# Output products in four groups of one tile, with down, residual and the last gate and up products moved forward, in a pipelined mixture-and-scan stage

## What was changed

The products of `outputs` are made and added tile by tile, in four groups with a bank each instead of two groups of two tiles: one in half state 29, two in 30 and one in 31, where two tiles each were in 30 and 31. `add_o` works on one tile of 256 columns, two tiles in half state 0 and two in 1 (before: two tiles each in 1 and 2). Gate and up pair 8 moves from half state 17 to 16, pair 9 from 19 to 18, with `silu` and `hide`; the sixth and seventh weight products (`comb`) stand ahead of the second step-size product in the list. Down products start in 21 instead of 22, residual products in 25 instead of 26, the transposes of the middle norm in 29 instead of 30, and what reads them moves as far. The number of multiplications is the same.

```diff
--- before.py
+++ after.py
@@ -824,10 +824,11 @@
                          ("g", 5), ("up", 5), ("fT", 1), ("g", 6), ("up", 6), ("comb", 0),
                          ("low",), ("comb", 1), ("logits", 1), ("g", 7), ("up", 7), ("comb", 2),
                          ("CT",), ("comb", 3), ("ranks",), ("g", 8), ("up", 8), ("comb", 4), ("dt", 0), ("comb", 5),
-                         ("g", 9), ("up", 9), ("dt", 1), ("comb", 6), ("comb", 7), ("dt", 2), ("dt", 3)]
+                         ("g", 9), ("up", 9), ("comb", 6), ("comb", 7), ("dt", 1), ("dt", 2), ("dt", 3)]
                       + [("down", i) for i in range(NT)]
-                      + [("res", j) for j in range(NB)] + [("mxT", 0), ("mxT", 1), ("o", 0), ("o", 1)], ahead=1)
-        early = [("o", 0), ("o", 1)]
+                      + [("res", j) for j in range(NB)]
+                      + [("mxT", 0), ("mxT", 1)] + [("o", i) for i in range(NT)], ahead=1)
+        early = [("o", i) for i in range(NT)]
 
         def states(n):
             return [("h", n, i) for i in range(NT)]
@@ -1020,10 +1021,10 @@
                             next_gate_up(t, j)
                     if b and n == 8:
                         store_b(t - 1, 1 - r)
-                    if a and n == 13 and more(t):
+                    if a and n == 12 and more(t):
                         sp.wait_ge(pt.ready, pt.done(t, "down", NT - 1))
                         load_gated(t + 1)
-                    if a and n == 14:
+                    if a and n == 13:
                         store_x2(t)
                     if s and n == 15:
                         if b:
@@ -1137,7 +1138,7 @@
                         scatter(t - 3, n - 9)
                     if b and n in (10, 12):
                         softplus_low(t - 1, (n - 10) // 2)
-                    if a and n == 13:
+                    if a and n == 12:
                         rstd(m, t)
                     if d and n == N - 1:
                         pool.wait_ge(scattered, 16 * 2 * NT * (t - 2))
@@ -1279,12 +1280,12 @@
                 nc.vector.tensor_tensor(parts[0:E0, :], parts_rest[0:E0, :], parts[0:E0, :], ALU.subtract)\
                     .then_inc(comb_parts, 1)
 
-            def add_o(seq, k):
-                if k == 0:
+            def add_o(seq, i):
+                if i == 0:
                     dve.wait_ge(x_in, 16 * (seq + 1))
-                dve.wait_ge(pt.ready, pt.done(seq - 1, "o", k))
-                tiles = f0_x[:, 2 * k:2 * k + 2, :].rearrange("p i e -> p (i e)")
-                nc.vector.tensor_tensor(tiles, pt.psum("o", k)[:, :], tiles, ALU.add).then_inc(pt.free("o", k), 1)
+                dve.wait_ge(pt.ready, pt.done(seq - 1, "o", i))
+                nc.vector.tensor_tensor(f0_x[:, i, :], pt.psum("o", i)[:, 0:E], f0_x[:, i, :], ALU.add)\
+                    .then_inc(pt.free("o", i), 1)
 
             def add_down(seq, i):
                 dve.wait_ge(pt.ready, pt.done(seq, "down", i))
@@ -1299,8 +1300,8 @@
                 nc.vector.tensor_tensor(tiles, pt.psum("out", k)[:, :], tiles, ALU.add).then_inc(pt.free("out", k), 1)
 
             def enter_statistics(seq):
-                for k in range(2):
-                    pt.wait_read(dve, seq - 1, "o", k)
+                for i in range(NT):
+                    pt.wait_read(dve, seq - 1, "o", i)
                 statistics(f0, seq)
 
             def middle_statistics(seq):
@@ -1405,27 +1406,26 @@
                 s1 = Steps(dve, f1_step, STEPS_F1, t - 3)
 
                 def first_mixture(at):
-                    if at == 1:
-                        add_o(t, 0)
-                    if at == 2:
-                        add_o(t, 1)
+                    if at in (0, 1):
+                        add_o(t, 2 * at)
+                        add_o(t, 2 * at + 1)
                     if at == 3:
                         enter_statistics(t)
                     if at == 8:
                         rank(r0, t, 0, s0)
-                    for j in {8: (0,), 9: (1,), 10: (2,), 11: (3,), 12: (4,), 13: (5,), 14: (6,), 16: (7,), 18: (8,),
-                              20: (9,)}.get(at, ()):
+                    for j in {8: (0,), 9: (1,), 10: (2,), 11: (3,), 12: (4,), 13: (5,), 14: (6,), 16: (7,), 17: (8,),
+                              19: (9,)}.get(at, ()):
                         hide(t, j, d)
                     if at == 10:
                         weigh(r0, t, s0)
                     if at == 12:
                         split_comb(t, s0, b)
                         s0.close()
-                    for j in {14: (0,), 15: (1,), 16: (2,), 17: (3,), 18: (4,), 19: (5,), 21: (6, 7)}.get(at, ()):
+                    for j in {14: (0,), 15: (1,), 16: (2,), 17: (3,), 18: (4,), 19: (5,), 20: (6, 7)}.get(at, ()):
                         weigh_hidden(t, j)
-                    for i in {23: (0,), 24: (1,), 25: (2,), 26: (3,)}.get(at, ()):
+                    for i in {22: (0,), 23: (1,), 24: (2,), 25: (3,)}.get(at, ()):
                         add_down(t, i)
-                    if at == 26:
+                    if at == 25:
                         middle_statistics(t)
 
                 def scan_inputs(at):
@@ -1591,15 +1591,15 @@
                             copy_T(f0.xT, t, "xT", k)
                     if at == 9:
                         exp_gap(r0, t)
-                    for j in {7: (0,), 8: (1,), 9: (2,), 10: (3,), 11: (4,), 12: (5,), 13: (6,), 15: (7,), 17: (8,),
-                              19: (9,)}.get(at, ()):
+                    for j in {7: (0,), 8: (1,), 9: (2,), 10: (3,), 11: (4,), 12: (5,), 13: (6,), 15: (7,), 16: (8,),
+                              18: (9,)}.get(at, ()):
                         silu(t, j)
                     if at == 11:
                         round_comb(t)
-                    if at == 28:
+                    if at == 27:
                         pt.wait_read(act, t, "up", H0 - 1)
                         normalise(m, t)
-                    if at == 31:
+                    if at == 30:
                         for k in range(KE):
                             copy_T(m_xT[r], t, "mxT", k)
 
@@ -1640,7 +1640,7 @@
                         softplus_log(t - 1, 1)
 
                 def gates(at):
-                    if at == 29:
+                    if at == 28:
                         if b:
                             act.wait_ge(dt_done, 2 * t)
                         for j in range(NB):
@@ -1722,16 +1722,14 @@
                                             ident[:, :], start=True, stop=True)
                 last.then_inc(pt.ready, 1)
 
-            def outputs(t, k):
-                if k == 0:
+            def outputs(t, i):
+                if i == 0:
                     pe.wait_ge(gated_in, 16 * (t + 2))
-                pe.wait_ge(pt.free("o", k), pt.before(t, "o", k))
-                for i in (2 * k, 2 * k + 1):
-                    out = pt.psum("o", k)[:, i % 2 * E:(i % 2 + 1) * E]
-                    for g in range(NCG):
-                        nc.tensor.matmul(out, f0_h[:, g, i * P:(i + 1) * P], o_w[:, g, :], start=(g == 0), stop=False)
-                    last = nc.tensor.matmul(out, one_row[:, :], o_b[:, :], start=False, stop=True)
-                last.then_inc(pt.ready, 1)
+                pe.wait_ge(pt.free("o", i), pt.before(t, "o", i))
+                out = pt.psum("o", i)[:, 0:E]
+                for g in range(NCG):
+                    nc.tensor.matmul(out, f0_h[:, g, i * P:(i + 1) * P], o_w[:, g, :], start=(g == 0), stop=False)
+                nc.tensor.matmul(out, one_row[:, :], o_b[:, :], start=False, stop=True).then_inc(pt.ready, 1)
 
             def gate_up(t, j):
                 r = j % RING_G
@@ -1889,31 +1887,27 @@
                         run(b, ("CT",), weights_C, t)
                         combs(3)
                         run(d, ("ranks",), ranks, t)
+                        gate_ups(8)
                     if at == 17:
-                        gate_ups(8)
                         combs(4)
                     if at == 18:
                         run(b, ("dt", 0), step_size, t, 0)
                         combs(5)
+                        gate_ups(9)
                     if at == 19:
-                        gate_ups(9)
+                        combs(6, 7)
                         run(b, ("dt", 1), step_size, t, 1)
-                    if at == 20:
-                        combs(6, 7)
-                        run(b, ("dt", 2), step_size, t, 2)
-                    if at == 22:
-                        run(b, ("dt", 3), step_size, t, 3)
-                        run(a, ("down", 0), down, t, 0)
-                    if 23 <= at < 26:
-                        run(a, ("down", at - 22), down, t, at - 22)
-                    if 26 <= at < 30:
-                        run(s, ("res", at - 26), residual, t, r, at - 26)
-                    if at == 30:
+                    if at in (20, 21):
+                        run(b, ("dt", at - 18), step_size, t, at - 18)
```

(14 more changed lines are left out.)

## The program it belongs to

```python
# layer 1, its last product (the Toeplitz part is stored as "gated")
out = u * out
return out @ o_w + o_b
# layer 2, mixture of 16 routed and 2 shared experts
gs = jnp.einsum('td,ndm->tnm', flat, wg_s)
us = jnp.einsum('td,ndm->tnm', flat, wu_s)
out = jnp.einsum('tnm,nmd->td', jax.nn.silu(gs) * us, wd_s)
...
g = jnp.einsum('td,edm->tem', flat, wg_r)
u = jnp.einsum('td,edm->tem', flat, wu_r)
h = jax.nn.silu(g) * u
h = h * comb[:, :, None]
out = out + jnp.einsum('tem,emd->td', h, wd_r)
# layer 3, selective scan with 16 states
x_and_res = x @ W_in
xc, res = (x_and_res[..., :di], x_and_res[..., di:])
...
dt = jax.nn.softplus(dt_r @ W_dt + b_dt)
dA = jnp.exp(jnp.einsum('bld,dn->bldn', dt, A))
...
    h = dA_t * h + dBx_t
    y = jnp.einsum('bdn,bn->bd', h, C_t)
...
y = y * jax.nn.silu(res)
out = y @ W_out
```

## Baseline

| | |
|---|---|
| median of 3 runs | 4733.09 us (4729.91 to 4734.56) |
| profiled execution: own time, span | 4727.06 us, 4725.3 us |
| TensorE (PE) busy | 3922.8 us, 83% |
| VectorE (DVE) busy | 3165.2 us, 67% |
| ScalarE (ACT) busy | 2565.2 us, 54% |
| GpSimd (POOL) busy | 2130.0 us, 45% |
| granted clock of TensorE, mean | 0.886 |
| scan, L1360, mean of one | 1205 ns, x1024 |
| accumulation, L1373, mean of one | 736 ns, x960 |
| decay, L1573, mean of one | 689 ns, x1024 |
| silu, L1580, and copy of the C weights, L1533, one of each | 0.60 us, 0.20 us |
| VectorE idle ahead of the scans that start at 2601.01, 2652.95 and 2661.64 us | 1.23, 1.30 and 2.10 us |

### One profiled run, no edit

One profiled execution on the slowest core, in us unless ns is written; L12 is line 12 of the kernel. 1 busy time (PEld: TensorE's weight loads), 2 busy tenths in 40 slices (PEclk: granted clock), 3 DMA queues, 4 the chain that ended last, 5 costly groups with the idle time before them and its releaser, 6 DMA issues. The chain is left out here.

```text
span 4725.3 us, 67105 instructions
## 1 busy us (share of the span) xinstructions
PE 3922.8 (83%) x21236; PEld 2715.7 (57%) x21236; DVE 3165.2 (67%) x5066; ACT 2565.2 (54%) x3411; POOL 2130.0 (45%) x1344
## 2 busy tenths in 40 slices
PE   5899999778888888888887888888888866479998
PEld 5776666344455455555554545555546444368887
DVE  6444444323988889888889898888888989611111
ACT  3877677414756556656566566565565644223222
POOL 2000000002456465564554655645646557468786
PEclk8999999889888888988988889888888866689999
DMA  3566567741122122221221122212212111068886
GB/s 108 130 170 168 163 169 194 227 135 54 48 66 65 50 61 61 61 57 54 70 61 54 57 65 59 57 52 70 63 52 61 41 41 43 27 190 218 221 222 166
DMA packets 320358, 464.51 MB, mean 98 GB/s; under 512 B 32505, under 2 KB 200570, under 8 KB 309610
## 3 DMA queue, kind: packets, MB, share of 16 engines
q1 hardware_dynamic: 278314, 340.14, 25.2%
q0 software_dynamic: 41664, 119.73, 9.6%
HBM read 364.32 MB, written 106.73 MB: 100 GB/s over the span
## 5 line engine op out<-in xcount | busy, mean ns | idle before, releaser
L1098 POOL TENSOR_TENSOR m_dBx<-dtx,m_B 128x1024 f32<-128x1024 f32 x512 | 1207.0, 2361 | 1224.2 <-DVE m_h L1360 1223.5
L1573 ACT ACTIVATE bank<-m_dt,A 128x512 f32<-128x512 f32 x1024 | 696.1, 689 | 1019.1 <-DVE m_h L1360 1016.5
L1360 DVE TENSOR_TENSOR_SCAN m_h<-bank,m_dBx 128x512 f32<-128x512 f32 x1024 | 1192.0, 1205 | 61.5 <-ACT bank L1573 40.4
L1808 PE MATMUL bank<-ident,m_h 128*128 128x128 f32 x4096 | 681.8, 318 | 267.2 <-DVE m_acc L1373 247.7
L1808 PEld LDWEIGHTS bank<-ident,m_h 128*128 128x128 f32 x4096 | 552.8, 164 | 510.7 <-DVE m_h L1360 180.9
L1373 DVE SCALAR_TENSOR_TENSOR m_acc<-bank,m_CT,m_acc 128x512 f32<-128x512 f32 x960 | 667.5, 736 | 226.8 <-PE bank L1808 224.6
L1702 PE MATMUL bank<-f_xT,gu_w 128*128 128x512 f32 x1280 | 635.1, 643 | 3.7 <-issue 2.0
L1702 PEld LDWEIGHTS bank<-f_xT,gu_w 128*128 128x128 f32 x1280 | 259.0, 214 | 277.6 <-issue 266.4
L592 PE MATMUL t_bank<-t_T,t_V 128*16 128x128 f32 (+3 forms) x6144 | 398.6, 280 | 0.0
L1052 POOL MEMSET half<- 128x4 f32 x1 | 0.1, 102 | 817.9 <-issue 817.9
L592 PEld LDWEIGHTS t_bank<-t_T,t_V 128*16 128x16 f32 (+3 forms) x6144 | 314.7, 118 | 83.7 <-issue 78.9
(11 more groups left out here) (220 smaller groups left out, 5937.2 us busy)
## 6 DMA issues: line engine op xcount, KB each, us to landing
m_B<-b_rows SPq DMA_DIRECT2D x256, 256.0 KB, 3.3
t_T<-pad_coefficients SPq DMA_DIRECT2D x192, 304.0 KB, 3.7
gu_w<-in_gu_w SPq DMA_DIRECT2D x160, 256.0 KB, 3.9
convolved<-t_result SPq DMA_DIRECT2D x96, 256.0 KB, 2.4
t_conv<-convolved SPq DMA_DIRECT2D x96, 256.0 KB, 3.9
gated<-t_gated SPq DMA_DIRECT2D x96, 256.0 KB, 3.7
f_h<-gated SPq DMA_DIRECT2D x16, 1536.0 KB, 9.6
out<-f_x SPq DMA_DIRECT2D x32, 512.0 KB, 4.2
```

The costliest lines, as they stand in the source:

```text
L1098: nc.gpsimd.tensor_tensor(m_dBx[:, part, :], dtx[:, part, :], m_B[:, n % 2, :].unsqueeze(1).to_broadcast([P, HALF, L]), ALU.mult)\
L1360: nc.vector.tensor_tensor_scan(m_h[n % 2][:, j, :], decay_bank[k % RING_A][:, :], m_dBx[:, j, :], 0.0, ALU.mult, ALU.add).then_inc(scanned, 1)
L1573: nc.scalar.activation(decay_bank[k % RING_A][:, :], m_dt[r][:, j, :], ACT.Exp, scale=A[:, j, n:n + 1])\
L1808: last = nc.tensor.transpose(ph.psum("h", n, i)[:, j * P:(j + 1) * P], m_h[n % 2][:, j, i * P:(i + 1) * P], ident[:, :])
```

## A guess before measuring

VectorE was taken to set the pace, with accumulations waiting for TensorE's transposes. 7 us idle against about 5 us gained made 2 us slower in each of 14 turns: 4733 + 28 = 4761, predicted 4760 us, range 4706 to 4808.

## On the chip

Slower: a run takes 2.8% more time than it did.

| | before | changed |
|---|---|---|
| median, same chip | 4731.5 us (4723.0 to 4734.6, 4 runs) | 4860.96 us (4854.88 to 4861.76, 4 runs) |
| ratio | | 1.0284, 95% interval 1.0272 to 1.0296 |
| profiled execution, span | 4725.3 us | 4858.6 us |

The change makes the kernel 2.8% slower, about 129 us. The forecast was 4760 us, with a range to 4808 us: the direction is right, the size is missed by 100 us.

A forecast was written before the change was run, and what follows sets the result against it.

The forecast's parts named there:

- 7 us lost: Half state 17: pair 8's chain takes about 9 us against 2.25 us of VectorE scans, leaving VectorE 7 us idle.
- 5 us gained a turn: Whole turn: regrouped outputs about 3 us less, earlier last gate and up pair 2.2 us less, about 5 us in all.
- the up product takes the bank of the C weights: Half state 17: up product 8 needs the bank ScalarE copies out only behind silu 8, which waits for the gate product.
- 1.8 to 2.4 us on the gate product: Pair 8's chain on TensorE: gate product takes 1.8 to 2.4 us, and the up product the same.
- The first transposes, put at 0.6 us: End of pair 8's chain on TensorE: a first transpose after the up product takes 0.6 us.
- 3 at the outputs: End of a turn: four output tiles spread over three half states as one, two, one cost about 3 us less.
- 2.2 at pair 9: Last gate and up pair, a half state earlier: waits of 1.75 and 1.23 us become about 0.8, 2.2 us less.
- Down and residual products only shift: Down and residual products, started earlier: they only shift, with no gain or cost counted.
- The prediction's case for the other side: Pair 8's chain hides half its 7 us, boundary gives 4: turn gains 2 us, 4705 us; faster by over 0.2%: 0.22.

## Looking back

### Why the size was wrong: two products in the pair's chain ran at half the clock, and the gains did not come

**The main cause.** The forecast was 7 us lost and 5 us gained a turn, so 2 us slower in each of 14 turns, 4760 us; the kernel took 4861 us, 129 us more than before. Gate and up pair 8 was moved ahead of the transposes of half state 17, and this is the whole of the 129 us. With that one move undone the changed kernel took 4715.5 us, 0.2% less than the kernel before on the same chip; with that move alone the kernel before took 4887.4 us. In the changed kernel VectorE idles 10.2 us a turn, on average over these 14 turns, ahead of an accumulation that had no idle time before, 145 us over the execution.

**The mechanism was forecast.** The prediction said that the up product takes the bank of the C weights, that ScalarE empties this bank only behind silu 8 and two decays, and that VectorE waits for the transposes behind the pair. The trace of the changed kernel shows this chain step by step: gate product 3.55 us, table load 1.28, silu 0.60, table load 1.28, decays 1.30, copy 0.20, up product 3.78, transposes. With ScalarE's copy moved ahead of silu 8, the pause of 4.80 us in TensorE went and the kernel took 4741.3 us, so that the wait for the bank, with what it does to the up product, costs 115 to 120 us.

By the Trainium skill, ScalarE: Activation LUTs, What ACT_TABLE_LOAD costs, a load takes about 1283 ns, which the trace confirms with 1.28 us. The page adds a drain and comes to 2.66 us for each switch; here the silu starts 1.30 us after its load began and the next load 0.61 us after the silu began, so the measured chain has no such drain, and the measurement decides.

**The term that was mis-sized.** The prediction put 1.8 to 2.4 us on the gate product and as much on the up product, and 7 us idle on the whole. They took 3.55 and 3.78 us, and VectorE idled 10.91 us in the turn whose gate product starts at 2836.56. The upper figure, 2.4 us, is half of the pair of before, 4.87 us; but that pair was not uniform: its first products ran at half rate and its last ones at full rate. A pair of eight instructions that ran at a granted clock of 1.00 throughout, at 2755.35 in the trace of before, took 3.60 us, so 1.8 us is the time of four at full rate, and 4.87 us leave about 3.1 us for the gate product (an estimate). The first transposes, put at 0.6 us, took 1.0 us up to the start of the accumulation. Windows of TensorE (busy time, granted clock, share of the DMA engines, GB/s), before around the same pair one turn later, where it took 4.48 us, and then changed:

```profile
2760.00:2764.40 4.40, 0.98 (x8) 1.00 0.26 67
2764.40:2768.00 3.60, 3.54 (x13) 0.53 0.02 5
2768.00:2772.00 4.00, 4.00 (x16) 0.99 0.13 47
```

```profile
2836.00:2840.00 4.00, 3.64 (x6) 0.57 0.02 4
2840.00:2845.00 5.00, 0.20 (x2) 0.82 0.15 52
2845.00:2849.00 4.00, 4.00 (x7) 0.50 0.00 0
```

The idle time of TensorE in the changed kernel, in two parts:

```profile
2840.10:2843.10 3.00, 0.01 (x1) 1.00 0.14 51
2843.10:2844.90 1.80, 0.00 (x0) 0.51 0.19 61
```

Before, one wait of 3.5 us stands ahead of the transposes and the pair; the granted clock is 0.53 over the next 3.6 us and 0.99 after that, so the up product runs at full rate, about 1.8 us. In the changed kernel the gate product runs at 0.57. Then TensorE idles for ScalarE; the clock is back at 1.00 from 2840.1 to 2843.1, while there is nothing to run, and falls again to 0.50, which is 1.2 of 2.4 GHz, before the up product starts and for all of its 3.8 us. So the wait in the middle of the chain made the up product longer as well; with the copy moved ahead, and no such wait, both products together took 5.40 us. The surplus over the forecast is 3.2 us a turn on average (10.2 against 7), some 45 us in 14 turns. By the Trainium skill, TensorE: Matmul & The Clock Gate, Part 1: The HAM clock gate, the array's clock is halved when the engine has been idle and comes back when it has been busy; these rows agree: 0.57 after an idle time of 3.1 us, 1.00 after the gate product, 0.50 after 4.80 us idle.

**The gains that did not come.** The prediction took off 5 us a turn: 3 at the outputs and 2.2 at pair 9. The trace of the changed kernel has 0.7 us over all half states but 17 (a turn grew by 10.1 us and half state 17 by 10.8, means of eleven turns), and with pair 8 put back the whole rest of the change is worth 6 us, where 5 us a turn would be 70.

- Pair 9 a half state earlier was to take 2.2 us out of two waits, 1.75 and 1.23 us. Both waits are gone in every kernel with this move. But with pair 8 put back a new one stands ahead of the accumulation of half state 19, 3.1 us on average, as pair 9 is now ahead of transposes too, and half states 18 to 21 take 22.0 us against 21.9 before: nothing is gained. In the changed kernel this wait is only 0.3 us and the stretch is 2.9 us shorter, so the gain there shows only beside the long wait at half state 17, and pair 9 alone does not make it.

- The down products start earlier, and the waits ahead of the accumulations beside them are still there. In the changed kernel these two are 4.74 and 1.21 us:

```profile
2880.42 1.41 DVE L1374 SCALAR_TENSOR_TENSOR m_acc<-bank,m_CT,m_acc 128x512 f32<-128x512 f32 x2 [4.74 <-PE bank L1806]
...
2885.62 1.41 DVE L1374 SCALAR_TENSOR_TENSOR m_acc<-bank,m_CT,m_acc 128x512 f32<-128x512 f32 x2 [1.21 <-PE bank L1806]
```

  On average they are 3.4 and 1.2 us, against 2.9 and 1.2 us before in half states 23 and 26. TensorE is the slower engine in that stretch: a tile of down products and the transposes start 5.2 us apart (2880.57 and 2885.76), VectorE's half state takes 3.9 us where it waits for nothing. But this is only 0.5 of the 2.2 us by which half states 22 to 27 became longer.

- "Down and residual products only shift" was wrong, and it is the larger part of the 2.2 us, about 1.8. GpSimd's norm statistics moved with them, and its next state input now runs beside VectorE's addition for the second half of the step sizes, in half state 27. The maximum ahead of it (L1350, L1351) and this addition (L1352, L1353), before and then changed, and then GpSimd in the changed kernel:

```profile
2825.32 2.31 DVE L1350 TENSOR_TENSOR m_xc<-m_xc,f_x 128x1024 f32<-128x1024 f32 x1
2827.66 1.22 DVE L1352 TENSOR_TENSOR m_dt<-m_dt,m_xc 128x1024 f32<-128x1024 f32 x1
```

```profile
2906.81 1.70 DVE L1351 TENSOR_TENSOR m_xc<-m_xc,f_x 128x1024 f32<-128x1024 f32 x1
2908.55 3.26 DVE L1353 TENSOR_TENSOR m_dt<-m_dt,m_xc 128x1024 f32<-128x1024 f32 x1
```

```profile
2905.07 5.64 POOL L1099 TENSOR_TENSOR m_dBx<-dtx,m_B 128x1024 f32<-128x1024 f32 x2
```

  The same addition takes 3.26 us where it took 1.22; its mean over 15 turns rose from 1.23 to 2.98 us, 26 us in all, in every kernel with this move, and it stayed at 1.23 us where pair 8 alone was moved. The maximum ahead of it won back a part (2.45 to 1.99 us). With pair 8 put back, the maxima and additions of half states 22 to 27 together take 2.8 us a turn more than before, and the waits there 2.5 us less: the one eats up the other, and the stretch takes 35.1 us as before. The trace shows the overlap; that the move of the statistics alone makes it was not tried. By the Trainium skill, SBUF — State Buffer, Who interferes with whom, a VectorE instruction with two SBUF inputs contends with a GpSimd instruction that reads SBUF, and the later one waits; the trace agrees: GpSimd's two products take 5.64 us, where the mean of one is 2.38 us, and the addition, started at 2908.55, ends at 2911.81, which is 1.1 us, about its own length when alone, after GpSimd's end at 2910.71.

- The end of the turn gained 1.2 us instead of 3. The forecast counted the waits that two groups make and left out the one that two tiles in half state 30 still make: VectorE waits 4.00 us ahead of the accumulation of half state 31 after the change, where it waited 2.86 us there and 1.70 to 4.10 us in half state 0 before. And the 1.2 us are not from the four groups: with pair 8 put back, half states 28 to 2 take 37.5 us with four groups and 37.2 us with two, and the kernels took 4715.5 and 4721.9 us.

The prediction's case for the other side does not add up either: 3.5 us of cost against 4 and 2.2 us of gains is 2.7 us a turn, or 4695 us, where it has 2 us and 4705.

**What stays open.** Half state 8 became 1.1 us longer, by a longer wait for TensorE; nothing was run on it. The time with the copy moved scattered over 60 us. The mean granted clock of these runs falls as they get longer, from 0.897 at 4727 us to 0.889 at 4787 us; which of the two brings the other is not known.

### What to carry to other kernels

Before a product is moved ahead of work on the critical path, follow its output bank: who reads the product that used the bank last, and in which place of that engine's order. If that reader stands behind something that itself needs the moved product, the two engines take turns and the critical engine waits for the sum. A product's time is not the half of a pair whose parts ran at different clocks: read the granted clock over each part. And a wait taken away at one place can come back at the next transposes, or as two engines that now run beside each other: with pair 8 put back, 5 us a turn were forecast and about 0.4 came. Sum the waits and the instruction times of the whole turn, not of one spot.

### What was not expected of the hardware

In this chain TensorE's products took double: the four instructions of the up product took 3.78 us behind 4.80 us of idle time, at a granted clock of 0.50, where eight of the same form took 3.60 us at 1.00. A VectorE addition of 1024 elements with both inputs in SBUF took 1.22 us alone and 3.26 us beside a GpSimd product.
